# Two score products of one chunk of maxima, split over two filler steps of the attention loop

## The chip, the cores and the metric

The kernel runs on one core of a Trainium2 chip. The metric is the device time of one execution in microseconds (us), and smaller is better. TensorE (PE in the profile), VectorE (DVE), ScalarE (ACT), GpSimd (POOL) and SyncE (SP) each run their own queue of instructions in order and wait for one another through semaphores.

## What is computed

One block of a transformer on four sequences of 2048 tokens of width 512: a layer norm, an attention of 16 heads in which only the 409 queries of largest norm of each head are used, and a feed-forward part on values rounded to a 4-bit format. The attention, cut to what matters here:

```python
top_u = max(1, L // TOP_FACTOR)                      # 2048 // 5 = 409
query_norms = jnp.linalg.norm(Q, axis=2)
_, top_idx = jax.lax.top_k(query_norms, top_u)
Q_sel = jnp.take_along_axis(Q, top_idx[:, :, None], axis=1)
scores = jnp.einsum('bud,bld->bul', Q_sel, K) * scale
attn = jax.nn.softmax(scores, axis=-1)
out_sel = jnp.einsum('bul,bld->bud', attn, V)
```

## The kernel before

The kernel has stages one after another: queries, keys and values, the attention (`attend`, from about 660 to 1618 us of the profiled execution), and the feed-forward part. The attention works head by head, 64 heads (16 of each sequence). A softmax needs the maximum of each query's scores, so the scores of a head are computed twice: first with queries on the partitions, for the maxima alone, and later with keys on the partitions, for the exponentials and the weighted sum.

The maxima of head h come in seven chunks (`CH` = 7). The 410 queries (409 and one to make the number even) are three tiles of 128 and one of 26. Chunks 0 to 5 are the three full tiles, each with one half of the 2048 keys: two products of 512 columns (line 1397) into the two banks of one buffer `ps_max`, then one reduce of 1024 columns by VectorE (line 1252). Chunk 6 is the tile of 26 queries: four products side by side (line 1401), reduced by line 1255 and then by a small turn over TensorE (`by_group`, line 1258; `gather_last`, line 1413). There are two buffers `ps_max`, and the chunks use them in turn. TensorE raises the semaphore `max_ready` after the last product of a chunk (line 1403), VectorE raises `max_done` after its reduce, and line 1392 makes the products of chunk c wait until chunk c − 2 of the same head is reduced.

The loop over heads has one slot for each head, written out for the first five and the last three and as a loop of two slots for the others. A slot has eight steps (`STEPS` = 8). In step k TensorE first computes the scores of 256 keys for the exponentials of the slot's own head i (`scores`, two products, line 1435) into the single buffer `ps_exp`; ScalarE takes them as exponentials (line 1340); the scores of the next step wait for that (`p_done`). Between one step's scores and the next, TensorE does other work, called a filler here. In odd steps it is the weighted sum of two earlier steps (`weigh`, line 1446). In even steps it is what `CHUNKS_AT` (line 1086) and its neighbours give:
- step 0: turning the queries of head i + 2 (line 1383), then chunks 3 and 4 of the maxima of head i + 1;
- step 2: chunks 5 and 6 of head i + 1;
- step 4: the gather for chunk 6 of head i + 1, chunk 0 of head i + 2, and turning the output of head i − 1 (line 1457);
- step 6: the maxima of head i + 1 turned to a row (line 1422), then chunks 1 and 2 of head i + 2.

VectorE does its side in the same order: chunks 3 and 4, chunks 5 and 6, a copy of the queries, the rest of the maxima, chunk 0, the division of the output, chunks 1 and 2. The maxima of head 0 and the first three chunks of head 1 are computed ahead of the loop (`first`).

Of the kernel before, what the change touches and what calls it, by code (L numbers as in the profile page):

```python
# [50 lines left out]
def need(eng, sem, value):  # L51

    if isinstance(value, int) and value <= 0:
        return
    eng.wait_ge(sem, value)
# [1016 lines left out]
def attend(nc, keep, scratch, con, ffn, early):  # L1072
# [4 lines left out]
    CH = FULL + 1  # L1077
# [4 lines left out]
    OUT_AT = 2  # L1082
    GATHER_AT = 4
    TURN_AT = 4
    ROWS_AT = 6
    CHUNKS_AT = {0: ((1, 3), (1, 4)), 2: ((1, 5), (1, 6)), 4: ((2, 0),), 6: ((2, 1), (2, 2))}
    with ExitStack() as stack:
# [29 lines left out]
        max_ready, max_done, top_step, top_done = (keep.sem("max_ready"), keep.sem("max_done"), keep.sem("top_step"),  # L1117
                                                   keep.sem("top_done"))
# [14 lines left out]
        def rows_of(t, total=NQ):  # L1133
            return min(P, total - t * P)
# [14 lines left out]
        def has(i, d):  # L1149

            return not isinstance(i, int) or 0 <= i + d < BH

        with nc.Block() as block:
# [47 lines left out]
            def in_turn(i, u, d):  # L1201

                h = i + d
                if isinstance(i, int):
                    return (h // 2 + 1) * 16
                return (h + (2 - (u + d) % 2)) * 8
# [26 lines left out]
            def _(ve):  # L1233
# [13 lines left out]
                def max_chunk(h, u, c):  # L1247
                    t, half = c // 2, c % 2
                    ve.wait_ge(max_ready, h * CH + c + 1)
                    ps = ps_max[(u + c) % 2]  # L1250
                    if c < FULL:
                        ve.tensor_reduce(top[:, t, half:half + 1], ps[:, :, :].rearrange("p a n -> p (a n)"), AX.X, ALU.max,  # L1252
                                         negate=True).then_inc(max_done, 1)
                    else:
                        ve.tensor_reduce(top_last[:, :], ps[:, 0, :], AX.X, ALU.max, negate=True).then_inc(max_done, 1)
                        ve.wait_ge(max_done, h * CH + CH)
                        need(ve, top_gathered, h)
                        ve.tensor_scalar(by_group[:, :], group[:, :], top_last[:, 0:1], None, ALU.mult).then_inc(group_step, 1)
# [17 lines left out]
                def divide(h, u, stored):  # L1276

                    ve.wait_ge(o_turned, h + 1)
                    turned = ps_misc[:, 0:QT * OROWS].rearrange("p (t r) -> p t r", r=OROWS)
                    ve.tensor_copy(o_odd[:, :, :], turned[:, :, VTILE:OROWS]).then_inc(o_step, 1)  # L1280
                    ve.wait_ge(o_step, h * 3 + 1)
                    ve.tensor_tensor(o_both[:, :, :], turned[:, :, 0:VCOLS], o_odd[:, :, :], ALU.add).then_inc(o_step, 1)
                    ve.wait_ge(o_step, h * 3 + 2)
                    ve.reciprocal(o_inv[:, :], o_both[:, :, HD]).then_inc(o_step, 1)
                    ve.wait_ge(o_step, h * 3 + 3)
                    need(ve, o_stored[u], stored)
                    ve.tensor_tensor(o_rows_of[u][:, :, :], o_both[:, :, 0:HD],  # L1287
                                     o_inv[:, :].unsqueeze(2).to_broadcast([P, QT, HD]), ALU.mult).then_inc(o_divided, 1)

                def stored_before(i, u, d):  # L1290

                    h = i + d
                    if isinstance(i, int):
                        return h // 2 * 16 * QT
                    return (h - (u + d) % 2) * 8 * QT
# [9 lines left out]
                def slot(i, u):  # L1305
                    for k in range(STEPS):
                        if k == GATHER_AT and has(i, 1):
                            top_rows(i + 1)
                        for d, c in CHUNKS_AT.get(k, ()):
                            if has(i, d):  # L1310
                                max_chunk(i + d, (u + d) % 2, c)
                        if k == TURN_AT and has(i, -1):
                            divide(i - 1, 1 - u, stored_before(i, u, -1))
# [9 lines left out]
            def _(act):  # L1323
# [8 lines left out]
                def take_top(h, u):  # L1332
                    act.wait_ge(rows_ready, h + 1)
                    need(act, s_ready, h * STEPS - STEPS)
                    act.activation(q_exp[u][KROWS:KROWS + 2, :], ps_misc[0:2, 0:NQ], ACT.Copy).then_inc(rows_done, 1)
# [7 lines left out]
                def take_output(h):  # L1343
                    act.wait_ge(pv_done, h * STEPS + STEPS)
                    need(act, o_turned, h)
                    act.activation(o32[:, 0:NQ], ps_out[0:OROWS, 0:NQ], ACT.Copy).then_inc(o_done, 1)
# [7 lines left out]
                def slot(i, u):  # L1354
                    for k in range(STEPS):
# [3 lines left out]
                        if k == OUT_AT and has(i, -1):  # L1359
                            take_output(i - 1)  # L1360
                        if k == ROWS_AT and has(i, 1):
                            take_top(i + 1, 1 - u)
# [7 lines left out]
            def _(pe):  # L1370
# [13 lines left out]
                                         start=True, stop=True)  # L1384
                    last.then_inc(q_turned, 1)

                def scores_for_max(h, u, c, loaded):
                    t, half = c // 2, c % 2
                    if c == 0:
                        pe.wait_ge(km_in[u], loaded * 3)  # L1390
                        pe.wait_ge(qsel_done, h + 1)
                    need(pe, max_done, h * CH + c - 1)
                    ps = ps_max[(u + c) % 2]
                    if c < FULL:
                        for s in range(2):
                            at = half * HALF + s * 512
                            last = pe.matmul(ps[:, s, :], q_max[u][:, t * P:(t + 1) * P], k_max[u][:, at:at + 512],  # L1397
                                             start=True, stop=True)
                    else:
                        for j in range(4):  # L1400
                            last = pe.matmul(ps[j * HD:j * HD + Q_LAST, 0, :], q_max[u][:, t * P:NQ],
                                             k_max[u][:, j * QUARTER:(j + 1) * QUARTER], start=True, stop=True)
                    last.then_inc(max_ready, 1)

                def gather_last(h):
                    pe.wait_ge(group_step, h + 1)
# [8 lines left out]
                def rows(h):  # L1415

                    pe.wait_ge(top_done, h + 1)
                    if not isinstance(h, int) or h > 1:
                        pe.wait_ge(o_divided, h - 1)
                    for t in range(QT):  # L1420
                        n = rows_of(t)
                        last = pe.matmul(ps_misc[0:2, t * P:t * P + n], top_parts[0:n, t, :], con["ident16"][0:n, 0:n],
                                         start=True, stop=True)
                    last.then_inc(rows_ready, 1)

                def scores(i, u, k, loaded):

                    if k == 0:
                        pe.wait_ge(ke_in[u], loaded * 3)
                        pe.wait_ge(qexp_done, i + 1)  # L1430
                        pe.wait_ge(rows_done, i + 1)
                    need(pe, p_done, i * STEPS + k)
                    for s in range(PER):
                        at = (k * PER + s) * P
                        last = pe.matmul(ps_exp[:, s, 0:NQ], k_exp[u][:, at:at + P], q_exp[u][:, :], start=True, stop=True)  # L1435
                    last.then_inc(s_ready, 1)
# [34 lines left out]
                def slot(i, u):  # L1471
                    for k in range(STEPS):
                        scores(i, u, k, in_turn(i, u, 0))
                        if k == 1 and has(i, -1):
                            for c in (STEPS - 2, STEPS - 1):
                                weigh(i - 1, 1 - u, c, None)
                        elif k > 1 and k % 2 == 1:
                            for c in (k - 3, k - 2):
                                weigh(i, u, c, in_turn(i, u, 0))
                        if k == QUERIES_AT and has(i, 2):  # L1480
                            turn_queries(i + 2, u)
                        if k == GATHER_AT and has(i, 1):
                            gather_last(i + 1)
                        if k == ROWS_AT and has(i, 1):
                            rows(i + 1)
                        for d, c in CHUNKS_AT.get(k, ()):
                            if has(i, d):
                                scores_for_max(i + d, (u + d) % 2, c, in_turn(i, u, d))
                        if k == TURN_AT and has(i, -1):
                            turn_output(i - 1)  # L1490

                def last():
                    for k in (STEPS - 2, STEPS - 1):
                        weigh(BH - 1, 1, k, None)
                    turn_output(BH - 1)

                drive(pe, first, slot, last)


# [504 lines left out]
def build(nc, io):  # L2004
    with ExitStack() as top:
# [36 lines left out]
        with ExitStack() as early:  # L2042
# [8 lines left out]
            "dn": [keep.sb(f"dn{part}", [P, FC, D], F16) for part in range(2)],  # L2051
        }
        attend(nc, keep, scratch, con, ffn, early_q)
        feed_forward(nc, keep, io, scratch, con, proj, ffn)

# [29 lines left out]
```

## Time and profile before

| | us |
|---|---|
| median of 3 runs | 3348.01 |
| lowest and highest of them | 3347.06, 3349.36 |
| the profiled execution | 3345.33 |
| its span, from the first to the last instruction | 3343.5 |
| TensorE busy | 3179.0 |
| VectorE busy | 2576.7 |
| ScalarE busy | 1107.2 |
| GpSimd busy | 1533.4 |

The profile is of one execution. Its page lists, for each engine, the busy time, and for each group of instructions the line, the tiles that it writes and reads, the count, the busy time and the mean of one, and behind the second bar the idle time of the engine just before these instructions and what ended it. PE is TensorE's matmuls, PEld its loads of weights. Matmuls are pipelined and each one's end is modelled, so the distance between two starts tells more than the duration of one. A timeline merges neighbours of one form into a row: x4 is four instructions, and the time is that from the first's start to the last's end. A row of the windows gives the stretch, its length, the busy time (and number of instructions) of PE, PEld, DVE, ACT and POOL, the granted clock of TensorE (1.00 is 2.4 GHz, 0.50 is 1.2 GHz, with values between for a stretch in which it changed), the busy share of the DMA engines and GB/s.

### The profile page before, as it was taken

What the parts mean: (1) busy time and instruction counts of PE and PEld (TensorE: products, weight loads), DVE (VectorE), ACT (ScalarE), POOL (GpSimd) and SP (SyncE); (2) the same over time, 40 slices, a digit from 0 to 9 for tenths busy, and PEclk for the clock granted to TensorE, in tenths of its full rate; (3) what the DMA queues carried; (4) which work ended last, traced back from release to release, by engine and by line L of the source; (5) the groups of instructions that cost most, each with busy time, mean ns of one, the idle gap of its engine ahead of it and who ended that gap; (6) DMA issues with size and microseconds to landing.
All of it is one profiled execution on the core that took longest, in us unless ns stands there. A gap on an engine that the chain in (4) does not pass through costs nothing.

```text
span 3343.5 us, 49966 instructions
## 1 busy us (share of the span) xinstructions
PE 3179.0 (95%) x16684; PEld 1477.6 (44%) x16684; DVE 2576.7 (77%) x3945; ACT 1107.2 (33%) x1538; POOL 1533.4 (46%) x1358
## 2 busy tenths in 40 slices
PE   7989998799999999999499999999999999999998
PEld 3544454323333333333245555555555555555554
DVE  4647897566666666666289889998999989998896
ACT  6852122156666666666111111111111111111111
POOL 3431224346555565553244444444444444444542
PEclk9999999889999999999799999999999999999999
DMA  6756557645233233222201000000000000001000
GB/s 244 261 180 204 165 150 205 180 132 176 79 108 104 83 111 98 83 79 71 84 23 35 29 31 28 31 31 28 31 28 31 31 31 28 28 31 31 31 19 16
DMA packets 203479, 282.17 MB, mean 84 GB/s; under 512 B 59896, under 2 KB 115576, under 8 KB 202632
## 3 DMA queue, kind: packets, MB, share of 16 engines
q1 hardware_dynamic: 187016, 274.41, 26.0%
q0 software_dynamic: 16384, 6.76, 1.1%
q8 instruction: 43, 0.70, 0.1%
q14 instruction: 36, 0.29, 0.0%
HBM read 169.36 MB, written 111.70 MB: 84 GB/s over the span
## 4 chain that ended last, share of the span: by engine, by line
PE 48%; DVE 1%; issue 1%; POOL 1%; DMA 0%; ACT 0%; SPq 0%; POOLq 0%; DVEq 0%
PE f_u L1944 4%; PE f_g L1945 4%; PE f_u L1945 4%; PE f_u L1946 4%; PE f_g L1944 4%; PE f_g L1946 4%; PE f_d L1967 4%; PE f_d L1966 4%; PE f_d L1968 4%; PE f_t L1956 2%; PE f_w L1923 2%; PE f_w L1924 2%; PE f_w L1925 2%; PE f_t L1932 1%; PE f_w L1917 1%
## 5 line engine op out<-in xcount | busy, mean ns | idle before, releaser
L1252 DVE TENSOR_REDUCE top<-ps_max 128x1 f32<-128x1024 f32 x384 | 458.1, 1221 | 221.8 <-PE ps_max L1397 221.7
L1340 ACT ACTIVATE p<-ps_exp,p_bias 128x820 f32<-128x820 f32 x512 | 483.0, 943 | 357.1 <-PE ps_exp L1435 357.0
L1446 PE MATMUL ps_out<-p,v_tok 128*33 128x410 f32 x2048 | 403.5, 515 | 0.0
L1217 POOL DMA_INDIRECT o_d<-o_rows,chosen x256 | 248.9, 972 | 332.3 <-DVE o_rows L1287 263.3
L1877 ACT ACTIVATE silu<-f_g 128x512 f32<-128x512 f32 (+1 forms) x192 | 107.8, 561 | 797.8 <-PE f_u L1946 797.8
L1435 PE MATMUL ps_exp<-q_exp,k_exp 98*128 98x410 f16 x1024 | 267.8, 343 | 28.0 <-ACT p L1340 27.3
L442 POOL DMA_INDIRECT q_sel<-q_d,chosen x256 | 245.4, 958 | 91.3 <-issue 63.0
L1944 PE MATMUL f_g<-gu,xT_hi 128*128 128x512 f16 (+1 forms) x768 | 277.5, 361 | 1.0 <-DVE xT_lo L1682 1.0
L1946 PE MATMUL f_g<-gu,xT_lo 128*128 128x512 f16 (+1 forms) x768 | 277.5, 361 | 0.0
L1944 PE MATMUL f_u<-gu,xT_hi 128*128 128x512 f16 (+1 forms) x768 | 277.5, 361 | 0.0
L1946 PE MATMUL f_u<-gu,xT_lo 128*128 128x512 f16 (+1 forms) x768 | 277.5, 361 | 0.0
L1945 PE MATMUL f_u<-gu,xT_hi 128*128 128x512 f16 (+1 forms) x768 | 277.5, 361 | 0.0
L1945 PE MATMUL f_g<-gu,xT_hi 128*128 128x512 f16 (+1 forms) x768 | 277.5, 361 | 0.0
L1966 PE MATMUL f_d<-dn,hT_hi 128*128 128x512 f16 x704 | 267.9, 381 | 0.0
L1967 PE MATMUL f_d<-dn,hT_hi 128*128 128x512 f16 x704 | 267.8, 380 | 0.0
L1968 PE MATMUL f_d<-dn,hT_lo 128*128 128x512 f16 x704 | 267.8, 380 | 0.0
L1397 PE MATMUL ps_max<-k_max,q_max 96*128 96x512 f16 x768 | 215.2, 390 | 1.3 <-DVE top L1252 1.1
L1831 POOL TENSOR_TENSOR res<-x,f_z 128x512 f32<-128x512 f32 x64 | 81.1, 1267 | 285.2 <-DVE f_z L1741 285.2
L1808 POOL TENSOR_SCALAR f_rstd<-f_mv 128x1 f32<-128x1 f32 x64 | 88.3, 1380 | 226.6 <-DVE f_mv L1700 226.6
L1871 ACT ACTIVATE xT_hi<-f_t 128x512 f16<-128x512 f32 x64 | 38.2, 597 | 457.6 <-PE f_t L1932 457.6
L1446 PEld LDWEIGHTS ps_out<-p,v_tok 128*33 128x33 f32 x2048 | 97.7, 110 | 204.1 <-issue 203.8
L1435 PEld LDWEIGHTS ps_exp<-q_exp,k_exp 98*128 98x128 f16 x1024 | 63.9, 97 | 269.5 <-ACT p L1340 240.0
(244 smaller groups left out, 6532.3 us busy)
## 6 DMA issues: line engine op xcount, KB each, us to landing
k_max<-k_d SPq DMA_DIRECT2D x192, 128.0 KB
k_exp<-k_d SPq DMA_DIRECT2D x192, 128.0 KB, 2.5
v_d<-v SPq DMA_DIRECT2D x16, 1056.0 KB, 9.3
v_tok<-v_d SPq DMA_DIRECT2D x64, 264.0 KB, 2.7
x<-in_x SPq DMA_DIRECT2D x16, 1024.0 KB, 9.1
q_d<-q SPq DMA_DIRECT2D x16, 1024.0 KB, 4.3
a_in<-o_d SPq DMA_DIRECT2D x64, 256.0 KB, 2.6
f_x<-in_x SPq DMA_DIRECT2D x64, 256.0 KB, 2.6
```

The source lines that it names most:

```text
L442: pool.indirect_dma_start(early["q_sel"][u][0:n, t, :], None, q_rows, bass.IndirectOffsetOnAxis(ap=con["chosen"][0:n, t, h:h + 1], axis=0))\
L1217: pool.indirect_dma_start(o_rows, bass.IndirectOffsetOnAxis(ap=con["chosen"][0:n, t, h:h + 1], axis=0), o_rows_of[u][0:n, t, :], None).the ...
L1252: ve.tensor_reduce(top[:, t, half:half + 1], ps[:, :, :].rearrange("p a n -> p (a n)"), AX.X, ALU.max, negate=True).then_inc(max_done, 1)
L1340: act.activation(p32[k % PB][:, :, :], ps_exp[:, :, 0:NQ], ACT.Exp, bias=con["p_bias"][:, 0:1], scale=scale).then_inc(p_done, 1)
L1435: last = pe.matmul(ps_exp[:, s, 0:NQ], k_exp[u][:, at:at + P], q_exp[u][:, :], start=True, stop=True)
L1446: last = pe.matmul(ps_out[at:at + VCOLS, 0:NQ], v_tok[u][:, t, :], p32[k % PB][:, s, :], start=k == 0, stop=k == STEPS - 1)
L1944: pe.matmul(o, xT_hi[:, c, :], w_hi[:, c, c0:c0 + n], start=c == 0, stop=False)
L1945: pe.matmul(o, xT_hi[:, c, :], w_lo[:, c, c0:c0 + n], start=False, stop=False)
L1946: last = pe.matmul(o, xT_lo[:, c, :], w_hi[:, c, c0:c0 + n], start=False, stop=c == KC - 1)
L1966: pe.matmul(ps_d[:, :], hT_hi[:, c, :], w_hi[:, c, :], start=c == 0, stop=False)
L1967: pe.matmul(ps_d[:, :], hT_hi[:, c, :], w_lo[:, c, :], start=False, stop=False)
L1968: last = pe.matmul(ps_d[:, :], hT_lo[:, c, :], w_hi[:, c, :], start=False, stop=c == FC - 1)
```

## The change

Chunk 4 of the maxima of head i + 1 is split. Its first product stays in step 0 of slot i, behind the two products of chunk 3. Its second product, which writes the other bank of the same buffer, goes to step 2 and stands there ahead of chunks 5 and 6. The wait of line 1392 stays with the first product, and the raise of `max_ready` goes with the second. No product is added or left out. The maxima that are computed ahead of the loop are not split, nor is any other chunk; VectorE's program and those of the other engines stay as they are.

```diff
@@ -1082,6 +1082,7 @@
     OUT_AT = 2
     GATHER_AT = 4
     TURN_AT = 4
+    SPLIT, SPLIT_TO = 4, 2
     ROWS_AT = 6
     CHUNKS_AT = {0: ((1, 3), (1, 4)), 2: ((1, 5), (1, 6)), 4: ((2, 0),), 6: ((2, 1), (2, 2))}
     with ExitStack() as stack:
@@ -1384,15 +1385,16 @@
                                          start=True, stop=True)
                     last.then_inc(q_turned, 1)
 
-                def scores_for_max(h, u, c, loaded):
+                def scores_for_max(h, u, c, loaded, parts=(0, 1)):
                     t, half = c // 2, c % 2
                     if c == 0:
                         pe.wait_ge(km_in[u], loaded * 3)
                         pe.wait_ge(qsel_done, h + 1)
-                    need(pe, max_done, h * CH + c - 1)
+                    if 0 in parts:
+                        need(pe, max_done, h * CH + c - 1)
                     ps = ps_max[(u + c) % 2]
                     if c < FULL:
-                        for s in range(2):
+                        for s in parts:
                             at = half * HALF + s * 512
                             last = pe.matmul(ps[:, s, :], q_max[u][:, t * P:(t + 1) * P], k_max[u][:, at:at + 512],
                                              start=True, stop=True)
@@ -1400,7 +1402,8 @@
                         for j in range(4):
                             last = pe.matmul(ps[j * HD:j * HD + Q_LAST, 0, :], q_max[u][:, t * P:NQ],
                                              k_max[u][:, j * QUARTER:(j + 1) * QUARTER], start=True, stop=True)
-                    last.then_inc(max_ready, 1)
+                    if 1 in parts:
+                        last.then_inc(max_ready, 1)
 
                 def gather_last(h):
                     pe.wait_ge(group_step, h + 1)
@@ -1483,9 +1486,12 @@
                             gather_last(i + 1)
                         if k == ROWS_AT and has(i, 1):
                             rows(i + 1)
+                        if k == SPLIT_TO and has(i, 1):
+                            scores_for_max(i + 1, 1 - u, SPLIT, None, (1,))
                         for d, c in CHUNKS_AT.get(k, ()):
                             if has(i, d):
-                                scores_for_max(i + d, (u + d) % 2, c, in_turn(i, u, d))
+                                scores_for_max(i + d, (u + d) % 2, c, in_turn(i, u, d),
+                                               (0,) if (d, c) == (1, SPLIT) else (0, 1))
                         if k == TURN_AT and has(i, -1):
                             turn_output(i - 1)
```

## Rows read from the trace of the kernel before

**Rows 1.** Page, part 1: busy time, share of the span and instructions of each engine:

```profile
PE 3179.0 (95%) x16684; PEld 1477.6 (44%) x16684; DVE 2576.7 (77%) x3945; ACT 1107.2 (33%) x1538; POOL 1533.4 (46%) x1358
```

**Rows 2.** Page, part 5: line, engine, operation, tiles, count | busy us, mean ns | idle before:

```profile
L1252 DVE TENSOR_REDUCE top<-ps_max 128x1 f32<-128x1024 f32 x384 | 458.1, 1221 | 221.8 <-PE ps_max L1397 221.7
...
L1435 PE MATMUL ps_exp<-q_exp,k_exp 98*128 98x410 f16 x1024 | 267.8, 343 | 28.0 <-ACT p L1340 27.3
...
L1397 PE MATMUL ps_max<-k_max,q_max 96*128 96x512 f16 x768 | 215.2, 390 | 1.3 <-DVE top L1252 1.1
```

**Rows 3.** Waits of TensorE, 720 to 1560 us: us in total, times, longest:

```profile
PE ps_exp L1435 <- ACT p L1340: 20.6, 59, 0.4
```

**Rows 4.** Timeline, TensorE, one head: start, us, instruction, tiles, count [idle before]:

```profile
1016.41 0.52 PE L1435 MATMUL ps_exp<-q_exp,k_exp 98*128 98x410 f16 x2
...
1017.17 1.04 PE L1397 MATMUL ps_max<-k_max,q_max 96*128 96x512 f16 x4
1018.05 0.52 PE L1435 MATMUL ps_exp<-q_exp,k_exp 98*128 98x410 f16 x2
...
1020.00 0.52 PE L1435 MATMUL ps_exp<-q_exp,k_exp 98*128 98x410 f16 x2
1020.36 0.60 PE L1397 MATMUL ps_max<-k_max,q_max 96*128 96x512 f16 x2
1020.89 0.40 PE L1401 MATMUL ps_max<-k_max,q_max 96*26 96x512 f16 x4
1021.64 0.52 PE L1435 MATMUL ps_exp<-q_exp,k_exp 98*128 98x410 f16 x2 [0.35 <-ACT p L1340]
...
1023.59 0.52 PE L1435 MATMUL ps_exp<-q_exp,k_exp 98*128 98x410 f16 x2
1024.04 0.23 PE L1413 MATMUL ps_misc<-by_group,same_row 128*32 128x4 f32 x2
```

**Rows 5.** Timeline, ScalarE, the same head:

```profile
1017.05 0.94 ACT L1340 ACTIVATE p<-ps_exp,p_bias 128x820 f32<-128x820 f32 x1 [1.09 <-PE ps_exp L1435]
...
1020.64 0.94 ACT L1340 ACTIVATE p<-ps_exp,p_bias 128x820 f32<-128x820 f32 x1 [1.01 <-PE ps_exp L1435]
...
1022.20 0.94 ACT L1340 ACTIVATE p<-ps_exp,p_bias 128x820 f32<-128x820 f32 x1 [0.21 <-PE ps_exp L1435]
```

**Rows 6.** Timeline, VectorE, the same head:

```profile
1017.81 2.36 DVE L1252 TENSOR_REDUCE top<-ps_max 128x1 f32<-128x1024 f32 x2 [1.22 <-PE ps_max L1397]
1020.99 1.23 DVE L1252 TENSOR_REDUCE top<-ps_max 128x1 f32<-128x1024 f32 x1 [0.82 <-PE ps_max L1397]
1022.13 0.68 DVE L1255 TENSOR_REDUCE top_last<-ps_max 128x1 f32<-128x512 f32 x1
1022.85 0.28 DVE L1258 TENSOR_SCALAR by_group<-group,top_last 128x4 f32<-128x4 f32 x1
```

**Rows 7.** Timeline, VectorE and TensorE, the first head's maxima, ahead of the loop:

```profile
669.73 7.06 DVE L1252 TENSOR_REDUCE top<-ps_max 128x1 f32<-128x1024 f32 x6 [1.45 <-PE ps_max L1397]
...
671.01 1.03 PE L1397 MATMUL ps_max<-k_max,q_max 96*128 96x512 f16 x2 [0.47 <-DVE top L1252]
```

**Rows 8.** Timeline, TensorE, slot 0, granted clock 0.50:

```profile
688.97 0.61 PE L1401 MATMUL ps_max<-k_max,q_max 96*26 96x512 f16 x4
689.51 0.86 PE L1435 MATMUL ps_exp<-q_exp,k_exp 98*128 98x410 f16 x2
...
693.19 0.87 PE L1435 MATMUL ps_exp<-q_exp,k_exp 98*128 98x410 f16 x2
```

**Rows 9.** Timeline, TensorE, two idle times; windows (columns: see the profile section):

```profile
604.73 0.66 PE L994 MATMUL f_ps<-ident,f_quant 128*128 128x128 f32 x4 [3.09 <-POOL f_quant L705]
...
1592.18 0.52 PE L1435 MATMUL ps_exp<-q_exp,k_exp 98*128 98x410 f16 x2 [1.04 <-ACT p L1340]
...
605.00:609.00 4.00, 4.00 (x15) 1.59 (x14) 3.86 (x5) 0.60 (x1) 0.00 (x0) 0.59 0.93 222
1585.00:1605.00 20.00, 15.49 (x84) 4.52 (x84) 2.12 (x8) 11.38 (x14) 7.67 (x8) 1.00 0.03 6
```

## The prediction

> **What bounds the kernel now.** The list of groups comes first. The groups of the score products of the maxima (line 1397) and of the scores for the exponentials (line 1435) show what to look for: the first wait almost never, 1.3 us in all, the second 28.0 us, for the exponentials on ScalarE. VectorE's reduces (line 1252) wait 221.8 us for TensorE, so VectorE has time to spare as a whole [rows 2]. With TensorE busy 95% of the span [rows 1], the attention stage is a TensorE queue with one regular hole. The table of waits puts a size on it: 20.6 us in 59 waits at full clock, 0.35 us each [rows 3].
>
> The timeline of one head says where the hole is [rows 4]. Count the steps from the scores of line 1435. Step 0 runs from 1016.41 to 1018.05 (1.64 us), step 1 from there to 1020.00 (1.95), step 2 to 1021.64 (1.64), step 3 to 1023.59 (1.95). The odd steps are full of line 1446 and bound by TensorE. The even steps 0 and 2 are bound by the loop from scores to exponentials and back: there is one score buffer, the exponentials of step 2 start at 1020.64, take 0.94, and the scores of step 3 follow 0.06 after their end [rows 5]. In step 2 TensorE runs out of work 0.35 us before that, which is the hole. In step 0 its last product of line 1397 ends just as the exponentials release it: four products between 1017.17 and 1018.05 are 0.22 us each, and the exponentials from 1017.05 end at 1017.99.
>
> **What the change takes from step 0.** One product of 0.22 us leaves the step. The next scores still wait for exponentials that end at 1017.99, so the product leaves a hole of 0.22 us and the step stays at 1.64. I take 0. The bound on the other side is a step of 1.56, which is what the exponentials of steps 2 and 3 show between their starts (1020.64 and 1022.20) [rows 5]; that would be a gain of 0.08 us a head.
>
> **What it adds to step 2.** The product itself costs 0.22 us of TensorE and would fit in the hole of 0.35. But the semaphore max_ready for chunk 4 now rises after this second product, and chunk 6 writes the same score buffer as chunk 4 (the buffers alternate), so line 1392 makes chunk 6 wait until VectorE has reduced chunk 4. Before, that reduce ran in step 1, between 1017.81 and 1020.17 with chunk 3's, and was long over [rows 6]. Now it must run inside step 2, and TensorE takes its instructions in order: behind the waiting chunk 6 stand the scores of step 3, behind these the exponentials of step 3 on ScalarE and everything after.
>
> The chain, in us after the scores of step 2 start:
> - The moved product starts where the first product of chunk 5 started, 1020.36 − 1020.00 = 0.36 [rows 4].
> - VectorE starts 0.41 after the start of a chunk's second product: chunk 5's products start at 1020.36 and, 0.22 later, at 1020.58; its reduce starts at 1020.99 [rows 4, 6]. VectorE is idle then. The sum is 0.77.
> - The reduce alone takes 1.23 [rows 6]. The sum is 2.00.
> - A product that waits for a reduce starts 0.06 after its end. The only such waits are in the first head: the first of the reduces from 669.73, at the 1.22 of the group, ends at 670.95, and the released product starts at 671.01 [rows 2, 7]. The sum is 2.06. The two products of chunk 5 (0.44) end long before and hide under the reduce.
> - From chunk 6 to the scores of step 3: at full clock these scores always wait for ScalarE, so the trace shows no free one. Chunk 5 to chunk 6 takes 1020.89 − 1020.58 = 0.31, a product and a load of weights, and at half clock the scores follow chunk 6 by 689.51 − 688.97 = 0.54, the same at a clock half as fast [rows 4, 8]. I take 0.31. The sum is 2.37, against 1.64 before: 0.73 us lost a head, of which the hole that was there is already taken off.
>
> The bounds of the unknown terms: the last one is 0.22 if the weights are loaded under the wait, and 0.49 if the four products of chunk 6 (0.40) must end before them. With the gain of 0.08 in step 0 at the low end, a head loses 0.56 to 0.91.
>
> A rule of the Trainium skill speaks for the low end. The row shows no load ahead: chunk 6's own weights, of another width, came only with its matmuls, 0.31 after the product before [rows 4]. TensorE: Matmul & The Clock Gate, section "Architectural detail: the array is 16× 32×32, not 1× 128×128", says that TensorE's queue can pull loads of weights ahead of running matmuls. By that an estimated 0.09 us a head, 6 us in all, would be saved. I go by the row.
>
> **Where the late reduces go.** VectorE now runs chunks 4, 5 and 6 back to back from 0.77: two of 1.23 and one of 0.68 end at 3.9, and by_group (0.28) at 4.2 [rows 6]. TensorE's gather of the last chunk, which waits for it, stands in step 4, 2.37 + 1.95 + 0.45 = 4.77 after the start of step 2 (the 0.45 is 1024.04 − 1023.59) [rows 4]. So 0.5 us of slack is left of VectorE's shift, and the gather isn't late. The moved product has no wait of its own, and no DMA moves. By the code SyncE's loads of k_max are released by a finished head and needed about a head later, and GpSimd waits for VectorE's work of step 4, which shifts with TensorE.
>
> **Sum.** The split happens for the heads 1 to 63, 63 times: 63 × 0.73 = 46.0 us. On the profiled execution's 3345.33 us (1.8 over its span of 3343.5) that is 3391.3; on the median of the three runs, 3348.01, it is 3394.0, which I predict. The bounds 0.56 and 0.91 are 35 and 57 us: 3383 to 3405.
>
> **The rivals.** *The product fills the hole for nothing* (not slower). This is right if chunk 6 needn't wait beyond its turn, at 0.36 + 0.22 × 3 + 0.09 = 1.11 after the scores. The reduce would have to start before −0.2, ahead of the step in which its second half is computed. The order of the two waits in the code excludes it, unless the counts of max_done are not what I read. For it speaks only that step 2 has a hole at all. It gives 3348 − 63 × 0.08 = 3343, and no more than 63 × 0.35 = 22 us of gain, 3326, if ScalarE's loop gave way as well. This is also the case in which the change does not do what I say it does: 4%.
>
> *The clock falls.* The new hole of about 1 us (from 1.11 to 2.06) could bring the granted clock to 1.2 GHz. Against it: at the end of the stage TensorE idles 1.04 us in every other step, and the stretch from 1585 to 1605 still has the granted clock at 1.00; an idle time of 3.09 us, ending at 604.73, is followed by a granted clock of 0.59 [rows 9]. A step 3 at half clock takes 693.19 − 689.51 = 3.68 instead of 1.95 [rows 8]. If one step of each head fell so, 63 × 1.73 = 109 us come on top: 3503. I give 3%.
>
> The section "A second HAM failure mode: psum-queue depth-cycling" of the Trainium skill's page TensorE: Matmul & The Clock Gate describes this rival: small idle times between groups of matmuls, from cycling through PSUM buffers, made the clock swing between its levels. By that rule the trace from 1585 to 1605 should have shown a swing, and it does not.
>
> *The gather becomes late.* If the reduces took so much longer that by_group comes after 4.77, line 1413 would wait, and step 4 with it. It decides from 0.5 us of extra delay; at 0.3 beyond that it costs 63 × 0.3 = 19 us more, 3413. Two reduces in a row take 2.36 together [rows 6], so nothing points that way, and I give 3%.
>
> **How the numbers follow.** The forecast, chunk 6 waiting once a head, gets 90%. With a tenth of that for a size outside the bounds and the rivals beyond, the range of 3383 to 3405 holds about 80%. About 0.2%, 7 us, is what a measurement of this kernel can tell from no change. The first rival is nearly all within that (3%), with 1% for a gain beyond it; all else is slower, 96%.
>
> **What would show it.** In the profile after: line 1401 on TensorE should have about 0.9 us of idle time before it in each head, ended by VectorE's reduce of line 1252; the wait of line 1435 for ScalarE in step 3 should be gone, and a wait of about 0.2 us should stand before the scores of step 1. The head should take some 15.1 us, not 14.4, and step 2 be 2.37 us long. Lines 1944 to 1968 and all before 680 us should not move. The prediction is wrong if chunk 6 shows no wait, if steps other than step 2 grow, or if the granted clock in the stage is below 1.00.

## The result, and the profile after

The changed kernel takes 3397.18 us, the median of 3 runs (3395.51 to 3398.82), against 3348.01 before: 1.0146 times the time before, with a 95% interval of 1.0131 to 1.0160. It is 49.2 us slower. The profiled execution took 3398.82 us, with a span of 3397.0.

The page's groups of the attention, with the columns of [rows 2]. Line 1252 is now 1253, 1397 is 1399 (in the timelines below) and 1435 is 1438:

```profile
L1253 DVE TENSOR_REDUCE top<-ps_max 128x1 f32<-128x1024 f32 x384 | 458.3, 1221 | 280.2 <-PE ps_max L1399 280.2
...
L1438 PE MATMUL ps_exp<-q_exp,k_exp 98*128 98x410 f16 x1024 | 268.2, 344 | 12.0 <-ACT p L1341 6.3
```

The busy times of these groups are those of before to within 0.4 us: no work came or went. What changed is who waits. The waits of TensorE between 720 and 1600 us, with the columns of [rows 3]:

```profile
PE ps_max L1403 <- DVE top L1253: 51.4, 58, 0.9
PE ps_exp L1438 <- ACT p L1341: 0.3, 1, 0.3
```

Before, this table held one line, 20.6 us for ScalarE in step 3 [rows 3]. That line is gone, and chunk 6 (line 1403, before 1401) waits 0.89 us in each head for VectorE's reduce. The timeline of TensorE shows where, in the same steps of a head as [rows 4]:

```profile
1022.21 0.52 PE L1438 MATMUL ps_exp<-q_exp,k_exp 98*128 98x410 f16 x2
...
1022.97 0.82 PE L1399 MATMUL ps_max<-k_max,q_max 96*128 96x512 f16 x3
1023.93 0.52 PE L1438 MATMUL ps_exp<-q_exp,k_exp 98*128 98x410 f16 x2
...
1025.89 0.52 PE L1438 MATMUL ps_exp<-q_exp,k_exp 98*128 98x410 f16 x2
1026.24 0.81 PE L1399 MATMUL ps_max<-k_max,q_max 96*128 96x512 f16 x3
1027.94 0.40 PE L1403 MATMUL ps_max<-k_max,q_max 96*26 96x512 f16 x4 [0.89 <-DVE top L1253]
1028.27 0.52 PE L1438 MATMUL ps_exp<-q_exp,k_exp 98*128 98x410 f16 x2
...
1030.23 0.52 PE L1438 MATMUL ps_exp<-q_exp,k_exp 98*128 98x410 f16 x2
1030.68 0.23 PE L1416 MATMUL ps_misc<-by_group,same_row 128*32 128x4 f32 x2
```

And VectorE's of the same head, to set beside [rows 6]:

```profile
1023.62 1.23 DVE L1253 TENSOR_REDUCE top<-ps_max 128x1 f32<-128x1024 f32 x1 [1.23 <-PE ps_max L1399]
1026.66 2.36 DVE L1253 TENSOR_REDUCE top<-ps_max 128x1 f32<-128x1024 f32 x2 [1.82 <-PE ps_max L1399]
1028.93 0.68 DVE L1256 TENSOR_REDUCE top_last<-ps_max 128x1 f32<-128x512 f32 x1
1029.65 0.23 DVE L1259 TENSOR_SCALAR by_group<-group,top_last 128x4 f32<-128x4 f32 x1
```

Step 2, from 1025.89 to 1028.27, takes 2.38 us; before it took 1.64 [rows 4]. The reduces of chunks 3 and 4, which ran together in steps 0 and 1 [rows 6], have come apart: chunk 4's starts at 1026.66, with VectorE idle for 1.82 us before it, and chunk 6 follows 0.05 after its end at 1027.89.

The exponentials bracket the stage. The first of these rows is of after, the second of before (operation and count, shortest, median and longest ns, first and last start):

```profile
L1341 ACT ACTIVATE p<-ps_exp,p_bias x512: 944/944/946, 685.4 to 1654.3; 128x820 f32<-128x820 f32 x171
...
L1340 ACT ACTIVATE p<-ps_exp,p_bias x512: 943/943/945, 683.3 to 1603.3; 128x820 f32<-128x820 f32 x171
```

From the first to the last the stage went from 920.0 to 968.9 us, 48.9 more, nearly the whole 49.2 between the medians. The spans of these two executions differ by more, 53.5 us: 2.1 of it lie ahead of the stage and 2.4 behind it, where nothing was changed. The first exponentials of the experiments below start anywhere from 684 to 688 us.

### The profile page after: what moved, and what is told of

The parts are those of the page before. It is cut to its first block, busy times and chain, and to the rows that moved or that the text cites. A ratio compares the mean times of both kernels' runs of the same rounds, so it can differ in the third digit from the quotient of the medians.

```text
span 3397.0 us, 49966 instructions
## 1 busy us (share of the span) xinstructions
PE 3191.1 (94%) x16684; PEld 1477.8 (44%) x16684; DVE 2578.4 (76%) x3945; ACT 1108.3 (33%) x1538; POOL 1533.7 (45%) x1358
## 4 chain that ended last, share of the span: by engine, by line
PE 47%; DVE 1%; issue 1%; POOL 1%; DMA 0%; ACT 0%; SPq 0%; POOLq 0%; DVEq 0%
PE f_u L1952 4%; PE f_g L1952 4%; PE f_u L1950 4%; PE f_g L1950 4%; PE f_u L1951 4%; PE f_g L1951 4%; PE f_d L1972 4%; PE f_d L1974 4%; PE f_d L1973 4%; PE f_t L1962 2%; PE f_w L1929 2%; PE f_w L1930 2%; PE f_w L1931 2%; PE f_t L1938 1%; PE f_w L1923 1%
## 5 line engine op out<-in xcount | busy, mean ns | idle before, releaser
L1825 POOL TENSOR_TENSOR q_xq<-q_xn,q_scale 128x512 f32<-128x512 f32 x64 | 67.7, 1057 | 240.8 <-DVE q_xn L1624 240.8
```

## The experiments

Each experiment leaves or changes one part of the chain: second product of chunk 4, raise, reduce, chunk 6. Steps are counted between the starts of the scores (line 1438 or its like). The time before, on the same chips, was 3348.14 us beside the first four, 3348.83 beside the next three and 3350.41 beside the last two.

### The product without the wait

The kernel before, with one product more in step 2 (`twice` holds for chunk 5):

```diff
-                        for s in range(2):
+                        for s in (0, 0, 1) if twice else (0, 1):
```

> The kernel before, with the first product of chunk 5 computed twice in step 2: one more product of 0.22 us in the step, no later raise, no later reduce. Theory W (the loss is chunk 6's wait for the late reduce of chunk 4): the product lies in the hole of 0.35 us, step 2 stays at 1.64, the time at 3348 (3341 to 3355). Rival M (the loss is the work brought into step 2): at least 63 x 0.22 = 14 us more, 3362, and 3397 if the product alone makes the whole loss.

Measured: 3350.65 us, 1.0009 times the time before (0.9999 to 1.0018). Step 2 on TensorE:

```profile
1009.22 0.52 PE L1435 MATMUL ps_exp<-q_exp,k_exp 98*128 98x410 f16 x2
1009.58 0.81 PE L1397 MATMUL ps_max<-k_max,q_max 96*128 96x512 f16 x3
1010.32 0.40 PE L1401 MATMUL ps_max<-k_max,q_max 96*26 96x512 f16 x4
1010.86 0.52 PE L1435 MATMUL ps_exp<-q_exp,k_exp 98*128 98x410 f16 x2
```

Three products and chunk 6, and still 1.64 us from scores to scores. The work that the change brought into step 2 costs nothing there; it lies in the hole in front of the scores of step 3.

### The wait without the move

The changed kernel, with both products of chunk 4 in step 0 and the second computed again in step 2, where it raises the semaphore:

```diff
-                    if 1 in parts:
+                    if ready:
                         last.then_inc(max_ready, 1)
...
-                                               (0,) if (d, c) == (1, SPLIT) else (0, 1))
+                                               (0, 1), (d, c) != (1, SPLIT))
```

> The changed kernel, but both products of chunk 4 stay in step 0, and the second one is computed again in step 2, with the raise: the late reduce without any work taken from step 0. W: step 2 is 2.38 us as in the changed kernel, step 0 needs its old 1.64 to 1.67, the time is 3397 (3392 to 3402). Rival M: the product that is left in step 0 costs its 0.22 us again, 63 x 0.22 = 14 us over the changed kernel, 3411.

Measured: 3396.44 us, 1.0144 times the time before (1.0127 to 1.0161), against 3397.18 of the changed kernel. The same wait, of the same length, in the timeline and in the table of waits (720 to 1560 us):

```profile
1011.42 0.40 PE L1403 MATMUL ps_max<-k_max,q_max 96*26 96x512 f16 x4 [0.89 <-DVE top L1253]
...
PE ps_max L1403 <- DVE top L1253: 49.6, 56, 0.9
```

So the late raise makes the whole loss, and the product that left step 0 gave nothing that a median shows.

### The move without the wait

The changed kernel's order on TensorE, but VectorE reduces the two banks of chunk 4 apart, the first one in step 0. Chunk 6 writes the first bank alone, and waits for that reduce only:

```diff
-                    if 0 in parts:
+                    if c == FULL and not isinstance(h, int) or c == FULL and h > 0:
+                        pe.wait_ge(half_done, h)
+                    elif 0 in parts:
                         need(pe, max_done, h * CH + c - 1)
...
+                def first_half(h, u, c):
+                    ve.wait_ge(half_ready, h)
+                    ve.tensor_reduce(top[:, c // 2, c % 2:c % 2 + 1], ps_max[(u + c) % 2][:, 0, :], AX.X, ALU.max,
+                                     negate=True).then_inc(half_done, 1)
```

> The changed kernel's order on TensorE, but VectorE reduces the first bank of chunk 4 by itself in step 0 (512 columns) and the second in step 2, and chunk 6, which writes the first bank alone, waits for the first of these. The products stand where the change put them; the wait is gone. W: no idle time before line of chunk 6, step 2 back at 1.64, 3348 (3341 to 3355). Rival M: step 2 stays at 2.38, 3397. Rival R (VectorE's shifted reduces delay the gather of step 4): VectorE works 0.14 us more in each head and as late as in the changed kernel, so step 4 would stay longer and the time above 3360.

Measured: 3348.47 us, 0.9998 times the time before (0.9989 to 1.0008). TensorE's step 2, then VectorE's reduces:

```profile
1006.77 0.52 PE L1454 MATMUL ps_exp<-q_exp,k_exp 98*128 98x410 f16 x2
1007.13 0.81 PE L1416 MATMUL ps_max<-k_max,q_max 96*128 96x512 f16 x3
1007.87 0.40 PE L1420 MATMUL ps_max<-k_max,q_max 96*26 96x512 f16 x4
1008.41 0.52 PE L1454 MATMUL ps_exp<-q_exp,k_exp 98*128 98x410 f16 x2
...
1005.65 0.68 DVE L1269 TENSOR_REDUCE top<-ps_max 128x1 f32<-128x512 f32 x1
1007.55 0.69 DVE L1256 TENSOR_REDUCE top<-ps_max 128x1 f32<-128x512 f32 x1 [1.22 <-PE ps_max L1416]
```

The products stand where the change put them, the reduce of the second half of chunk 4 starts as late as in the changed kernel (0.78 us after the scores of step 2), and step 2 is back at 1.64. Nothing but the wait of chunk 6 for the late reduce was the cost. VectorE's late work, 0.54 us less here than in the changed kernel, delays nothing by itself.

### Half of the reduce

The changed kernel, with a reduce of 512 columns in place of 1024 for the split chunk (`short` holds for it), so that its maxima leave out half of the keys:

```diff
+                    if short:
+                        ve.tensor_reduce(top[:, t, half:half + 1], ps[:, 1, :], AX.X, ALU.max, negate=True)\
+                          .then_inc(max_done, 1)
```

> The changed kernel, but VectorE reduces only the second bank of the split chunk (512 columns instead of 1024; the maxima of chunk 4 leave out half of its keys). W: the reduce takes 0.68 instead of 1.22 us, so the chain of step 2 is 0.36 + 0.41 + 0.68 + 0.06 + 0.31 = 1.82, 0.18 over 1.64, and the time 3348 + 63 x 0.18 = 3360 (3354 to 3366). Rival M: the reduce's length doesn't count, 3397.

Measured: 3363.59 us, 1.0048 times the time before (1.0031 to 1.0065). TensorE's step 2, then VectorE's reduce of the split chunk:

```profile
1010.66 0.52 PE L1441 MATMUL ps_exp<-q_exp,k_exp 98*128 98x410 f16 x2
...
1012.18 0.40 PE L1406 MATMUL ps_max<-k_max,q_max 96*26 96x512 f16 x4 [0.35 <-DVE top L1253]
1012.52 0.52 PE L1441 MATMUL ps_exp<-q_exp,k_exp 98*128 98x410 f16 x2
...
1011.44 0.69 DVE L1253 TENSOR_REDUCE top<-ps_max 128x1 f32<-128x512 f32 x1 [1.82 <-PE ps_max L1402]
```

The reduce is 0.54 shorter (1.23 to 0.69), and so is the wait (0.89 to 0.35); the step is 0.52 shorter (2.38 to 1.86, where 1.82 was expected). The loss follows the reduce's length.

### The product later in the same step

The moved product behind chunk 5 instead of ahead of it. VectorE still reduces chunk 4 first, and waits for both raises of step 2 before it does:

```diff
-                        if k == SPLIT_TO and has(i, 1):
-                            scores_for_max(i + 1, 1 - u, SPLIT, None, (1,))
                         for d, c in CHUNKS_AT.get(k, ()):
+                            if (d, c) == (1, FULL) and has(i, 1):
+                                scores_for_max(i + 1, 1 - u, SPLIT, None, (1,))
```

> The changed kernel with the moved product behind the two products of chunk 5 instead of ahead of them; TensorE's work in step 2 is the same. Theory W (the chain from the moved product through the reduce to chunk 6): the product starts 0.43 later, step 2 takes 2.39 + 0.43 = 2.82, the time is 3397 + 63 x 0.43 = 3424 (3418 to 3430). A loss from the amount of work in step 2, or a wait that depends on VectorE's load alone, would leave 3397.

Measured: 3425.6 us, 1.0238 times the time before (1.0222 to 1.0253). The same work in the step, 0.43 us later:

```profile
1003.75 0.52 PE L1438 MATMUL ps_exp<-q_exp,k_exp 98*128 98x410 f16 x2
1004.11 0.81 PE L1399 MATMUL ps_max<-k_max,q_max 96*128 96x512 f16 x3
1006.24 0.40 PE L1403 MATMUL ps_max<-k_max,q_max 96*26 96x512 f16 x4 [1.32 <-DVE top L1253]
1006.57 0.52 PE L1438 MATMUL ps_exp<-q_exp,k_exp 98*128 98x410 f16 x2
```

Step 2 takes 2.82. That the second product stood first in its step was therefore the best place in step 2, and still too late.

### The product in step 1

The moved product in step 1, ahead of the weighted sums:

```diff
                         scores(i, u, k, in_turn(i, u, 0))
+                        if k == 1 and has(i, 1):
+                            scores_for_max(i + 1, 1 - u, SPLIT, None, (1,))
...
-                        if k == SPLIT_TO and has(i, 1):
-                            scores_for_max(i + 1, 1 - u, SPLIT, None, (1,))
```

> The changed kernel with the moved product in step 1, ahead of the weighted sums, instead of step 2. The reduce of chunk 4 then ends long before chunk 6, so W expects no wait in step 2 (1.64). But step 1 is full of TensorE's own work (1.95), so here the product costs its 0.22 or, with a load of weights, up to 0.31: 63 x 0.22 to 0.31 = 14 to 20 us, 3362 to 3368, though step 0 has a product less. If a product of 0.22 us were free anywhere, or step 0 gave it back: 3348.

Measured: 3359.5 us, 1.0029 times the time before (1.0019 to 1.0040).

```profile
1010.09 0.52 PE L1438 MATMUL ps_exp<-q_exp,k_exp 98*128 98x410 f16 x2
1010.44 0.38 PE L1399 MATMUL ps_max<-k_max,q_max 96*128 96x512 f16 x1
...
1012.26 0.52 PE L1438 MATMUL ps_exp<-q_exp,k_exp 98*128 98x410 f16 x2
...
1013.14 0.40 PE L1403 MATMUL ps_max<-k_max,q_max 96*26 96x512 f16 x4
1013.90 0.52 PE L1438 MATMUL ps_exp<-q_exp,k_exp 98*128 98x410 f16 x2 [0.35 <-ACT p L1341]
```

Chunk 6 doesn't wait, step 2 has its old hole of 0.35 again, and step 1 takes 2.17 us instead of 1.95: the product costs its 0.22, with no load of weights on top. The time lies below the 3362 to 3368 that were expected: 63 × 0.22 is 14 us, and only 10.7 lie between the medians (the interval is 6 to 13). Between the first and the last exponentials the profiled execution grew by 12.3 us. The written-out slots gain 0.08 each in step 0, which is under 1 us; what makes the rest of the difference stays open. So one product costs 0 in step 2, gives back about 0 in step 0, and costs 0.22 in step 1.

### A second split that uses the first one's hole

From the kernel with the two banks reduced apart. With its wait gone, the split leaves a hole in step 0; the second product of chunk 2 goes there from step 6 of the slot before, reduced in halves in the same way:

```diff
+                        if k == 0 and has(i, 1) and later(i + 1):
+                            scores_for_max(i + 1, 1 - u, 2, None, (1,))
...
-                                               (0,) if (d, c) == (1, SPLIT) else (0, 1))
+                                               (0,) if (d, c) in ((1, SPLIT), (2, 2)) else (0, 1))
```

> The kernel with the first bank of chunk 4 reduced early (no wait of chunk 6), and chunk 2 split in the same way: its second product goes from step 6 into the hole that the first split left in step 0 of the next slot, with both halves reduced apart. Step 6 took 1.68 and is TensorE's; with a product of 0.22 less it should fall to what ScalarE's loop allows, 1.56 to 1.64, and step 0 should stay at 1.56 to 1.67: 62 x 0.04 to 0.12 = 2 to 7 us less than the kernel before, 3341 to 3346. If a half reduced apart makes a new wait (chunk 4 or 6), it is slower than 3348.

Measured: 3340.94 us, 0.9976 times the time before (0.9966 to 0.9986). Step 6 and the step 0 that takes the product:

```profile
1011.16 0.52 PE L1467 MATMUL ps_exp<-q_exp,k_exp 98*128 98x410 f16 x2
1011.97 0.82 PE L1429 MATMUL ps_max<-k_max,q_max 96*128 96x512 f16 x3
1012.72 0.52 PE L1467 MATMUL ps_exp<-q_exp,k_exp 98*128 98x410 f16 x2
...
1014.67 0.52 PE L1467 MATMUL ps_exp<-q_exp,k_exp 98*128 98x410 f16 x2
...
1015.43 1.04 PE L1429 MATMUL ps_max<-k_max,q_max 96*128 96x512 f16 x4
1016.31 0.52 PE L1467 MATMUL ps_exp<-q_exp,k_exp 98*128 98x410 f16 x2
```

Step 6 takes 1.56 instead of 1.68, step 0 its 1.64 as before, and the time is at the lower edge of the 3341 to 3346 expected. This version is the fastest of all here, by 8 us against the kernel before. Splitting a chunk paid here where the product left a step that TensorE bounds, and no reduce was waited for.

### Longer holes

The kernel with the product later in the same step is called e5 here, the two kernels of this section e9 and e8. In three heads of e5's profiled execution the granted clock fell behind the hole of 1.32 us (last section). Two kernels went on from there. The first, e9, puts both products of chunk 4 behind chunk 5 (the edit is against e5):

```diff
-                                scores_for_max(i + 1, 1 - u, SPLIT, None, (1,))
-                            if has(i, d):
-                                scores_for_max(i + d, (u + d) % 2, c, in_turn(i, u, d),
-                                               (0,) if (d, c) == (1, SPLIT) else (0, 1))
+                                scores_for_max(i + 1, 1 - u, SPLIT, None)
+                            if has(i, d) and (d, c) != (1, SPLIT):
+                                scores_for_max(i + d, (u + d) % 2, c, in_turn(i, u, d))
```

> As e5, but both products of chunk 4 stand in step 2 behind chunk 5, so the raise comes 0.22 us later still: the idle time before chunk 6 should be 1.32 + 0.22 = 1.54 us, step 2 2.82 + 0.22 = 3.04. In e5, with 1.32, the granted clock fell in three heads of 62 and step 3 took 3.3 instead of 1.95 there. If the length of the wait alone counts: 3424 + 63 x 0.22 = 3438 (3433 to 3446, with a few falls as in e5). If a hole of this size brings the clock down in most heads: about 1.4 us more in each, up to 3530.

Measured: 3438.24 us, 1.0272 times the time before (1.0252 to 1.0292), and step 2 takes 3.03. The time came out, the hole did not: it is 1.32 again, since the extra product fills just what the raise comes later. The expectation counted the delay and forgot the work. So this run told nothing new of the hole's size; the granted clock did not fall in any head of the profiled execution.

In the second, e8, TensorE's order is that of e5, but VectorE takes chunk 5 ahead of chunk 4, and chunk 6 waits for both (the edit is against the changed kernel):

```diff
+                def swapped(h, u, c):
+                    ve.wait_ge(max_ready, h * CH + (5 if c == 5 else 6))
...
+                            if has(i, d) and (d, c) == (1, FULL):
+                                swapped(i + 1, 1 - u, SPLIT)
+                            if has(i, d) and (d, c) != (1, SPLIT):
+                                (swapped if (d, c) == (1, 5) else max_chunk)(i + d, (u + d) % 2, c)
...
-                        need(pe, max_done, h * CH + c - 1)
+                        need(pe, max_done, h * CH + c - (0 if c == FULL and (not isinstance(h, int) or h > 0) else 1))
```

> As e5, but VectorE reduces chunk 5 ahead of chunk 4, so that chunk 6 waits for two reduces: idle time of 1.32 + 1.14 = 2.46 less what runs beside it, about 2.25 us, and step 2 about 3.75. With the length of the wait alone: 3348 + 63 x 2.1 = 3480 (3470 to 3490). If the granted clock falls in most heads, a step or more of each head runs at 1.2 GHz, 1.4 us or more on top: 3570 or above. The stretch of the attention then shows a granted clock well under 1.00.

Measured: 3566.43 us, 1.0654 times the time before (1.0633 to 1.0675). Two rows of a head, and the window from 720 to 1580 us with the columns of [rows 9]:

```profile
1012.85 0.40 PE L1410 MATMUL ps_max<-k_max,q_max 96*26 96x512 f16 x4 [2.23 <-DVE top L1263]
...
1013.63 2.93 PE L1456 MATMUL ps_out<-p,v_tok 128*33 128x410 f32 x8
...
720.00:1580.00 860.00, 748.12 (x3771) 240.98 (x3771) 473.34 (x818) 427.57 (x532) 413.20 (x484) 0.91 0.31 90
```

The granted clock of this stretch is 0.91, and the weighted sums behind the hole shown take 2.93 us instead of 1.57. By the starts of the scores, step 3 took over 2.1 us in 41 of 61 heads. The length of the wait alone would have given some 3480; the time is close to the 3570 that was set for a clock that falls in most heads.

## Why the prediction was right, step by step

**The bound.** Two loops bound the stage by turns, TensorE's own work in the odd steps and in step 6, ScalarE's exponentials in step 2 and, in the loop's slots, in step 0; step 4 was not tried. The price of one product showed it in both directions: nothing in step 2, 0.22 us in step 1, and 0.12 us gained when it left step 6.

**The chain.** Each term, against the timeline after (in us after 1025.89): the first product at 0.35 (0.36 was predicted), VectorE's start at 0.77 (0.77), the end of the reduce at 2.00 (2.00), chunk 6 at 2.05 (2.06), the scores of step 3 at 2.38 (2.37). The term that had no row of its own, from chunk 6 to free scores, is 0.33; 0.31 was taken from a neighbour. The row at half clock, 0.54, was read as the same at half speed, but half of it is 0.27, so it supported the order of the size and not the 0.31. The load of weights came on top of the product, as the row had it, and not ahead: chunk 6's first load starts at 1027.94, with its first matmul.

**Step 0.** Taken at 0, with 0.08 as the bound. In the loop's slots it stayed: 1.72 us in the head shown (1022.21 to 1023.93), and the same alternation of 1.64 and 1.72 as before. In the written-out slots it went from 1.64 to 1.56, the bound. There are a few of these, and they give under 1 us together. The hole of 0.2 us that was announced there is only 0.14 in the row shown (the three products end at 1023.79), and the table of waits doesn't list it. That the product's absence gives nothing there is shown by the second experiment, which leaves it in step 0 and takes 3396.44 us.

**The shifted reduces.** by_group ends 3.99 after the scores of step 2 (4.2 predicted, with the overlap of reduces left out), the gather starts at 4.79 (4.77). The gather starts 0.45 after its step's scores, as before, so it is not late, and the third rival falls.

**The sum.** A head of the loop takes 15.11 us on the mean of 61 heads, against 14.36: 0.75, where 0.73 was predicted; times 61 that is 45.8. The slot of the first split, at half clock in part, took 2.3 us more, more than the 0.73 counted for it. TensorE's clock rose one step or two later there: the weighted sums in its step 5 took 2.95 us, and had taken 1.57 before. That slot's length differed among the experiments too, from 17.1 to 19.7 us, so this part is not the change's for certain. With some 0.8 of the last split slot it makes the 48.9 of the stage. Without what that first slot took beyond its share, 1.5 us, the change is worth some 47 us, against the 46.0 predicted.

**The rivals.** That the product fills the hole for nothing was right for the product and wrong for the wait; the first and third experiment show both halves of it apart. The clock did not fall at the hole of 0.89 us: the granted clock between 720 and 1600 us is 1.00. The stretch that the prediction set against this rival holds a little less than it says: from 1585 to 1605 us TensorE idles 1.04 us three times and about 0.7 us twice. It spoke for holes of about that length alone; longer ones did bring falls (last section).

## What to carry to other kernels

A product that is moved takes along the semaphore that it raises. Before splitting work that another engine waits for, ask which instruction waits for that engine's answer, and count from the raise to there: here 0.41 us to VectorE's start, 1.23 for the reduce and 0.06 back, against 0.75 us of work in between. The hole of 0.35 us in step 2 took in a product of 0.22 for nothing, but only where nothing in the same step waited for another engine's answer to it. Halving the answer left 0.22 us a head of the loss; reducing the early half apart, and waiting for that half alone, left nothing.

## What the runs showed of the hardware beyond that

A wait of 1.32 us, once a head, was followed in some heads by a fall of TensorE's clock, and one of 2.23 us in most. In the profiled execution of e5 the idle time before chunk 6 was 1.32 us in 62 heads, and in three of them the granted clock fell to 1.2 GHz right behind it. One of them:

```profile
849.14 0.40 PE L1403 MATMUL ps_max<-k_max,q_max 96*26 96x512 f16 x4 [1.31 <-DVE top L1253]
849.47 0.52 PE L1438 MATMUL ps_exp<-q_exp,k_exp 98*128 98x410 f16 x2
849.92 2.93 PE L1449 MATMUL ps_out<-p,v_tok 128*33 128x410 f32 x8
...
850.00:853.40 3.40, 3.40 (x10) 0.60 (x10) 1.34 (x5) 0.94 (x1) 0.49 (x1) 0.50 0.40 121
```

The last row is a window with the columns of [rows 9]: the granted clock is 0.50 while TensorE is busy all the time, and step 3 takes 3.31 us (the next scores start at 852.78) instead of 1.95. With the same 1.32 us in e9 it fell in no head, with 2.23 us in e8 in 41 of 61, and with 0.89 us in the changed kernel in none. The prediction's rival of the falling clock is thus real at longer holes; why 0.89 us stayed clear of it is not shown. The Trainium skill, TensorE: Matmul & The Clock Gate, section "A second HAM failure mode: psum-queue depth-cycling", describes small idle times between groups of matmuls that make the clock swing; e8 and e5 agree with it, the stretch of [rows 9] with its 1.04 us does not. What decides between a hole of 1.32 us that does and one that doesn't is not settled: it was seen in one execution of each. Among the executions without a trace, one of e5 (3433.70 us) and one of e9 (3445.13) took 7 to 8 us more than the others of their kernel, at a mean granted clock of 0.977 instead of 0.980 or more; a few more falls would do that, but no trace shows them.
